# A graph layer with a routed feed-forward: mix additions signalled tile by tile, pair one-hots compared with PSUM numbers and gated on ScalarE

### What is the reference?

```python
xn = _layernorm(x, axis=-1)
x = x + gnn(xn, W, src, dst, edge_weight) + mix(xn[None], Wqkv, Wout, gamma)[0]   # mix ends in a layernorm times gamma
x = x + ffn(_layernorm(x, axis=-1)[None], router_w, w1, w2, w3)[0]

def gnn(x, W, edge_row, edge_col, edge_val):
    support = jnp.matmul(x, W)
    return jax.ops.segment_sum(support[edge_col] * edge_val[:, None], edge_row, num_segments=3125)

def ffn(x, router_w, w1, w2, w3):
    probs = jax.nn.softmax(flat @ router_w.T, axis=-1)
    topk_probs, topk_idx = jax.lax.top_k(probs, 2)
    topk_probs = topk_probs / (jnp.sum(topk_probs, axis=-1, keepdims=True) + 1e-09)
    gates = jnp.einsum('nk,nke->ne', topk_probs, one_hot(topk_idx))
    h = _silu(h1) * h3                      # h1, h3: flat times w1, w3 of every expert
    return jnp.einsum('ne,nec->nc', gates, einsum('neh,ech->nec', h, w2))
```

### What does the change do?

Each of the 25 mix additions increments a new semaphore `x1_added`, and the router's transposes of a group wait for the tiles of that group instead of for one signal after all. ScalarE's order of work is the same up to its exponential: four router copies, the root at `var_ready` 3, and the other copies. The pair one-hots move into `arena`, where experts 5 to 7 will lie, so the loads of those three experts are issued after `pairs_placed` and VectorE's waits on `norm_out` and `x1_out` go. VectorE compares with numbers that lie in PSUM. The product with the gate moves from one GpSimd operation of five tiles to five ScalarE operations of one tile.

```diff
-        lane_hot = [norm_all[0:P, 0:T * L].rearrange("p (t q) -> p t q", q=L),
-                    norm_all[0:P, T * L:2 * T * L].rearrange("p (t q) -> p t q", q=L)]
-        block_hot = [accf[:, k * T * 2 * NBLK:(k + 1) * T * 2 * NBLK].rearrange("p (t f j) -> p t f j", f=2, j=NBLK)
-                     for k in range(2)]
+        hot_at = 5 * EB
+        lane_hot = [arena[0:P, hot_at + k * T * L:hot_at + (k + 1) * T * L].rearrange("p (t q) -> p t q", q=L)
+                    for k in range(2)]
+        hot_at = hot_at + 2 * T * L
+        block_hot = [arena[0:P, hot_at + k * T * 2 * NBLK:hot_at + (k + 1) * T * 2 * NBLK]
+                     .rearrange("p (t f j) -> p t f j", f=2, j=NBLK) for k in range(2)]
...
@@ SyncE
-            sp.wait_ge(x1_ready, 1)
+            sp.wait_ge(x1_added, T)
             sp.dma_start(out_rows[0:SPLIT], accf[0:SPLIT]).then_inc(x1_out, 16)
             sp.dma_start(out_rows[SPLIT:P], accf[SPLIT:P]).then_inc(x1_out, 16)
-            load_expert(5)
-            loaded(2)
-            loaded(3)
             for g in range(T // GB):
                 sp.wait_ge(norm_ready, GB * (g + 1))
...
-            load_expert(6)
-            load_expert(7)
-            for e in range(4, XP):
+            for e in range(2, 5):
+                loaded(e)
+            sp.wait_ge(pairs_placed, 1)
+            for e in range(5, XP):
+                load_expert(e)
+            for e in range(5, XP):
                 loaded(e)
@@ GpSimd
-                    pool.wait_ge(pair_blocks_hot, k * len(pair_tiles) + n + 1)
+                    pool.wait_ge(pair_gated, T * k + at.stop)
                     hot = block_hot[k][:, at, :, :]
                     shape = [P, at.stop - at.start, NBLK]
-                    steps.link(pool.tensor_tensor(hot[:, :, 1, :], hot[:, :, 0, :],
-                                                  gate[:, k, at].unsqueeze(2).broadcast_to(shape), ALU.mult))
                     pool.tensor_tensor(hot[:, :, 0, :], hot[:, :, 0, :],
                                        node_no[:, at].unsqueeze(2).broadcast_to(shape), ALU.mult)\
                         .then_inc(pair_values_hot, 1)
@@ ScalarE
             act.activation(probs, probs, ACT.Exp).then_inc(std_ready, 1)
+
+            for k in range(2):
+                for n, at in enumerate(pair_tiles):
+                    act.wait_ge(pair_blocks_hot, k * len(pair_tiles) + n + 1)
+                    for t in range(at.start, at.stop):
+                        act.activation(block_hot[k][:, t, 1, :], block_hot[k][:, t, 0, :], ACT.Copy,
+                                       scale=gate[:, k, t:t + 1]).then_inc(pair_gated, 1)
@@ TensorE
             def transpose_x1(g):
+                pe.wait_ge(x1_added, min((g + 1) * RP, T))
                 for t in tiles_of(g):
...
-            pe.wait_ge(x1_ready, 1)
             transpose_x1(0)
@@ VectorE
             def add_mix(t0, t1):
                 for t in range(t0, t1):
-                    steps.mark(v.scalar_tensor_tensor(acc_tile(t), Q[:, t * D:(t + 1) * D], rstd[:, t:t + 1], acc_tile(t),
-                                                      ALU.mult, ALU.add))
-                steps.wait()
+                    v.scalar_tensor_tensor(acc_tile(t), Q[:, t * D:(t + 1) * D], rstd[:, t:t + 1], acc_tile(t),
+                                           ALU.mult, ALU.add).then_inc(x1_added, 1)
...
-            dve.sem_inc(x1_ready, 1)
+            dve.wait_ge(x1_added, T)
...
-            dve.wait_ge(norm_out, 16 * 2 * (T // GB))
-            dve.wait_ge(x1_out, 32)
...
-                    v.tensor_tensor(block_hot[k][:, at, 0, :], block_no.unsqueeze(1).broadcast_to([P, n, NBLK]),
+                    v.tensor_tensor(block_hot[k][:, at, 0, :],
+                                    numbers_ps[0:P, 0:NBLK].unsqueeze(1).broadcast_to([P, n, NBLK]),
                                     pair_block[:, k, at].unsqueeze(2).broadcast_to([P, n, NBLK]), ALU.is_equal)\
                      .then_inc(pair_blocks_hot, 1)
-                    v.tensor_tensor(lane_hot[k][:, at, :], lane_row[0:P].unsqueeze(1).broadcast_to([P, n, L]),
+                    v.tensor_tensor(lane_hot[k][:, at, :], numbers_ps[0:P, 0:L].unsqueeze(1).broadcast_to([P, n, L]),
                                     pair_slot[:, k, at].unsqueeze(2).broadcast_to([P, n, L]), ALU.is_equal)\
                      .then_inc(pair_lanes_hot, 1)
```

More of the change, by code:

```diff
@@ L289, in gps_layer_program @@
         rxT = work[:, 7 * TX + 4 * T:7 * TX + 4 * T + 2 * RP * DC * P].rearrange("p (k c n) -> p k c n", k=2, n=P)
-        lane_hot = [norm_all[0:P, 0:T * L].rearrange("p (t q) -> p t q", q=L),
-                    norm_all[0:P, T * L:2 * T * L].rearrange("p (t q) -> p t q", q=L)]
-        block_hot = [accf[:, k * T * 2 * NBLK:(k + 1) * T * 2 * NBLK].rearrange("p (t f j) -> p t f j", f=2, j=NBLK)
-                     for k in range(2)]
+        hot_at = 5 * EB
[4 more added lines that the diff above has]
+                     .rearrange("p (t f j) -> p t f j", f=2, j=NBLK) for k in range(2)]
+        assert hot_at + 2 * T * 2 * NBLK <= XP * EB
         pair_tiles = [slice(t0, min(t0 + PT, T)) for t0 in range(0, T, PT)]
@@ L390, in gps_layer_program @@
         expert_map_ready = sem("expert_map_ready")
-        x1_ready = sem("x1_ready")
+        x1_added = sem("x1_added")
         x1_out = sem("x1_out")
@@ L395, in gps_layer_program @@
         pair_blocks_hot = sem("pair_blocks_hot")
+        pair_gated = sem("pair_gated")
         pair_lanes_hot = sem("pair_lanes_hot")
```

### Where does the old version spend its time?

How to read it: one execution, slowest core, us unless ns; L and a number is a source line. 1 busy time by engine, 2 the same in 40 slices (tenths; PEclk the granted TensorE clock), 3 DMA queues, 4 the chain that set the end, 5 groups by cost and what they waited for, 6 DMA issues and landing times.

```text
span 1332.3 us, 18888 instructions
## 1 busy us (share of the span) xinstructions
PE 1121.9 (84%) x4902; PEld 870.9 (65%) x4903; DVE 761.6 (57%) x1416; ACT 568.2 (43%) x1634; POOL 678.4 (51%) x774
## 2 busy tenths in 40 slices
PE   0888688868878999698777756599999999999996
PEld 0786566647646887587655446467777777777774
DVE  7796879887886888845597785712222222222221
ACT  1846687668865888633243212011111211211121
POOL 0006777677777777777774610623333333333332
PEclk9997899988998999899899975799999999999998
DMA  6202334533355333354735358011122121112221
GB/s 159 78 24 83 104 107 94 102 107 107 96 96 115 107 106 104 103 110 130 279 105 197 87 117 297 9 24 32 31 32 35 33 34 31 31 31 31 33 34 20
DMA packets 46797, 115.12 MB, mean 86 GB/s; under 512 B 11588, under 2 KB 20152, under 8 KB 46603
## 3 DMA queue, kind: packets, MB, share of 16 engines
q0 software_dynamic: 35328, 81.83, 27.1%
q1 hardware_dynamic: 10690, 30.73, 6.9%
q10 hardware_dynamic: 710, 1.75, 0.6%
HBM read 97.20 MB, written 17.07 MB: 86 GB/s over the span
## 4 chain that ended last, share of the span: by engine, by line
PE 62%; DVE 20%; issue 8%; ACT 4%; DMA 2%; POOL 2%; DVEq 1%; POOLq 0%; ACTq 0%
PE ps L1111 20%; PE ps L1126 11%; PE ps L924 10%; PE ps L889 7%; DVE state L1520 5%; PE ps L930 3%; PE ps L1119 3%; DVE arena L1329 2%; PE ps L1073 1%; PE ps L873 1%; DVE arena L1193 1%; PE ps L987 1%; DMA state<-support_table,work 1%; ACT state L689 1%; DVE arena L1327 1%
## 5 line engine op out<-in xcount | busy, mean ns | idle before, releaser
L568 POOL DMA_INDIRECT state<-support_table,work x512 | 488.9, 955 | 278.3 <-issue 106.9
L924 PE MATMUL ps<-state 128*125 128x256 f32 x1024 | 308.2, 408 | 83.4 <-DVE state L1520 40.2
L924 PEld LDWEIGHTS ps<-state 128*125 128x125 f32 x1024 | 188.5, 197 | 161.4 <-issue 80.7
L1520 DVE TENSOR_TENSOR state<-state,ps 125x256 f32 x512 | 213.8, 418 | 125.7 <-PE ps L924 80.8
L1111 PE MATMUL ps<-arena,work 128*128 x896 | 269.4, 453 | 0.8 <-ACT work L630 0.7
L889 PE MATMUL ps<-arena 125*128 125x272 f32 (+3 forms) x850 | 232.1, 397 | 7.5 <-ACT arena L673 4.0
L1111 PEld LDWEIGHTS ps<-arena,work 128*128 128x128 f32 x896 | 166.7, 191 | 79.2 <-issue 3.7
L1619 DVE TENSOR_TENSOR work<-ps,work 128x682 f32<-128x682 f32 x56 | 48.6, 869 | 284.0 <-ACT work L808 284.0
L689 ACT ACTIVATE state<-state,work 128x125 f32<-128x125 f32 x512 | 163.6, 386 | 111.1 <-DVE state L1376 111.0
L670 ACT ACTIVATE arena<-arena 125x136 f32<-125x136 f32 (+3 forms) x425 | 159.5, 391 | 104.4 <-DVE arena L1329 104.1
L889 PEld LDWEIGHTS ps<-arena 125*128 125x128 f32 x850 | 165.4, 198 | 36.3 <-issue 10.2
(11 more groups left out here) (210 smaller groups left out, 986.0 us busy)
## 6 DMA issues: line engine op xcount, KB each, us to landing
arena<-in_w_up SPq DMA_DIRECT2D x32, 341.0 KB, 7.1
state<-support_table,work POOLq DMA_INDIRECT x512, 2.8
arena<-in_w_down SPq DMA_DIRECT2D x16, 384.0 KB, 9.1
support_table<-state SPq DMA_DIRECT2D x5, 560.0 KB
x_out<-state SPq DMA_DIRECT2D x1, 2800.0 KB
norm_table<-state SPq DMA_DIRECT2D x5, 560.0 KB
state<-in_x SPq DMA_DIRECT2D x3, 560.0 KB
state<-in_x ACTq DMA_DIRECT2D x2, 560.0 KB
```

Source lines behind the costliest of these rows:

```text
L568: pool.indirect_dma_start(out=gbuf[:, n % RG, :], out_offset=None, in_=support_table, in_offset=bass.IndirectOffsetOnAxis(ap=gidx[:, n:n + ...
L924: pe.matmul(slot_ps(n), onehot[:, n % RG, :], gbuf[:, n % RG, :], start=True, stop=True)\
L1520: v.tensor_tensor(a, a, slot_ps(n), ALU.add).then_inc(chunk_added, 1)
```

### How fast was the old version?

| | |
|---|---|
| median of 3 runs | 1335.02 us (1334.04 to 1336.4) |
| the profiled execution | 1334.08 us, span 1332.3 us |
| PE busy | 1121.9 us (84%) |
| DVE busy | 761.6 us (57%) |
| POOL busy | 678.4 us (51%) |
| ACT busy | 568.2 us (43%) |
| mean granted TensorE clock | 0.937 of full speed |

### What was predicted before the run?

The routing stage's engines were taken to work in series, so a step saved there ends the kernel earlier by as much. Router, one-hots and loads summed as 1335.0 - 1.0 - 6.2 + 2.0 = 1329.8 us, range 1326.5 to 1332.8.

### What happened to the run time?

The kernel needs nearly the same time, 0.17% less.

| | before | changed |
|---|---|---|
| median of 20 runs each | 1334.06 us (1329.64 to 1336.65) | 1331.49 us (1329.14 to 1335.43) |
| ratio to before, 95% interval | 1 | 0.9983 (0.9975 to 0.9991) |
| span of the profiled execution | 1332.3 us | 1328.3 us |
| DVE busy | 761.6 us | 753.3 us |
| ACT busy | 568.2 us | 579.6 us |

The kernel is faster by 0.17%. The medians differ by 2.6 us; 5.2 us had been forecast.

The account below looks back on a forecast made before the run.

Parts of the forecast that it names:

- the likeliest case: Whole kernel: faster, chance 0.85, beside 0.11 for within 0.2% and 0.04 for slower.
- Router, gain of 1.0 us: Routing stage: TensorE starts some 9 us earlier, root stays at 799.60, matmuls begin near 800.45 instead of 801.44.
- One-hots, gain of 6.2 us: Pair one-hots: ten groups at 1.34 instead of 2.02 us save 6.8, less about 0.6 for longer first hand-over.
- its price for VectorE's two compares: Pair one-hots, per group: about 1.25 us, from the 0.82 us lane compare and a shorter one.
- TensorE's pace: Pair one-hots: TensorE sets the pace at 1.34 us per group, ten groups.
- The gather, loss of 2 us: First block's gather, 2.82 us on quiet queues: sharing with loads of experts 5 to 7 adds about 2 (1 to 4).
- The sum: Whole kernel: 1335.0 - 1.0 - 6.2 + 2.0 = 1329.8 us.
- The way to a slower kernel: First three blocks: late loads hold up gathers and scatters some 5 us each, making 1341 us; slower had chance 0.04.

### Why was the prediction right in direction and put the gain at twice its size?

The kernel became faster, 1331.49 us against 1334.06, a ratio of 0.9983 (0.9975 to 0.9991). The forecast was 1329.8 us from a starting time of 1335.0, a gain of 5.2 us where 2.6 us were measured. The time lies between the forecast bounds of 1326.5 and 1332.8, the direction is right, and the likeliest case, over 0.2% faster, was put too surely at 0.85: the measured gain is 0.17%. The time came nearer to the forecast than the gain did, because the starting time was 1.0 us too high; that is luck.

**Main cause.** The pair one-hots became 5.96 us shorter (22.09 to 16.13 us), because GpSimd's two products no longer set the pace. Either part of the change does most of that alone: VectorE's comparisons with numbers in PSUM, by which the two engines no longer hold each other up (16.34 us with this part only), or the move of one product to ScalarE (17.58 us). The loads of experts 5 to 7, made late because the one-hots now take their place in `arena`, gave 4.18 us of it back: the first block's gather took 7.00 us instead of 2.82.

- **Router, gain of 1.0 us: right, 0.98 us.** The time from the first addition to VectorE's first use of the logits went from 40.71 us (779.77 to 820.48) to 39.73 us (779.33 to 819.06). TensorE did start 9 us earlier, and ScalarE, which runs its program in order, stood 11.24 us at a root whose input follows all additions. The prediction had named this root as the thing that stops the gain. With eight copies ahead of the root instead of four, and nothing else altered, the logits came 8.2 us earlier, counted from the first addition, and the kernel took 1322.16 us, 0.9910 of before. So the missing 8 us lay in that order.
- **One-hots, gain of 6.2 us: near in size (5.96 us), with an incomplete reason and some luck.** The prediction let the gain come from one of GpSimd's two products leaving it, and gave the PSUM numbers no part of their own, though its price for VectorE's two compares, 1.25 us, is that of compares that nothing hinders. With both products on GpSimd and the numbers in PSUM the stage took 16.34 us; with the product on ScalarE and the numbers in SBUF it took 17.58 us. GpSimd's pace had been slow because the compares read two SBUF operands at the same time: the gate product fell from 1.23 to 0.66 us, and two of them took 1.35 us per group. The two parts overlap: alone the PSUM numbers give 5.75 us and ScalarE's product 4.5 us of the 5.96 (22.09 less each stage's time), since TensorE's matmuls are the next limit, and with the numbers in SBUF VectorE's 1.55 us per group is close behind. These are single profiles, and the code of the changed stage itself took 16.13, 16.90 and 17.08 us in three, so a difference of under 1 us between two of them shows nothing. The luck is in TensorE's pace: 1.34 us is the length of ten matmuls that stand by themselves. Without gaps some 80 matmuls took 8.70 us at a granted clock of 1.00, about 1.1 us for ten, and the first 19 took 4.10 us at 0.50, about 2.2 us for ten (estimates from these two windows of the changed kernel). Together the hundred took 13.46 us, which happens to be close to ten times 1.34.
- **The gather, loss of 2 us: the step that missed; it measured 4.18 us.** This term is what made the forecast gain too large, and it came out just past its upper bound of 4 us. The loads (6.55 MB, not 6.7) kept the DMA engines busy through the whole gather, with a share of 1.01 at 371 GB/s. The kernel before with only these loads made late took 1337.78 us against 1334.43, with a gather of 6.64 us; the changed kernel with the loads held until two blocks were gathered took 1326.84 us, with a gather of 2.74 us. The price stood in the trace of the kernel before. There weight loads run beside the gathers of the edges' rows from about 710 to 724 us. Over 700 to 745 us the median of 25 such gathers is 2.8 us, which hides them. From 716 to 724 us the loads took 75.3% of the DMA time, and six gathers had a median of 5.8 us from issue to landing, the slowest 6.8:

```profile
q1 hardware_dynamic: 929, 2.34, 75.3%
...
state<-support_table,work POOLq DMA_INDIRECT x6, 5.8
```

From 726 to 745 us, without loads, eleven gathers had a median of 2.7 us:

```profile
state<-support_table,work POOLq DMA_INDIRECT x11, 2.7
```

So a gather beside such loads takes 3 to 4 us more, where the prediction put 2. The move of the one-hots into `arena`, for which the loads had to be late, saved nothing by itself: from VectorE's first use of the logits to its first compare it took 14.61 us before and 14.60 us after, and in neither did VectorE wait for the stores whose waits the change took away. A kernel with the one-hots left in their old place and the early loads kept was not run.

- **The sum.** With the measured terms it is 0.98 + 5.96 - 4.18 = 2.8 us, against 2.6 us between the medians. The profiled executions differ by 4.0 us in span: 0.44 us of that was there ahead of the additions, and some 0.8 us come after the first expert matmul, where the first block took 6.70 us instead of 7.69 us, at a granted clock of 0.74 instead of 0.64. Both come from one execution each and aren't claimed for the change.
- **The way to a slower kernel, 5 us on each of three blocks: did not happen.** The second and third gathers were stretched too, to 6.3 and 6.0 us, but TensorE did not wait for them: the second block's up matmuls took 4.85 us, before and after, and came right behind the first block's work. Only the first gather has no other work to hide behind.

Two statements of the Trainium skill bear on this. "SBUF — State Buffer", section "SBUF: two separate sides", says that VectorE and GpSimd arbitrate for one port pair as an exclusive lock, which a VectorE instruction takes when it has two SBUF inputs and GpSimd reads SBUF. The traces agree: 0.82 us compares grew to 1.27 us beside a GpSimd product with SBUF numbers and stayed at 0.81 us with PSUM numbers. "DMA: Bandwidth & Descriptors", section "Queues, rings and completion order", says that each DMA engine goes round the queues it has work for and finishes a whole packet before it changes. The gather's 7.00 us beside loads on another queue is in line with that; the runs don't show the packets' order.

### What carries over to other kernels?

A signal given earlier is worth only what every engine behind it can use: follow it through each engine's program to the first instruction that waits for something else, and move that instruction (here the root) before judging the signal. When a buffer moves into space that a load will fill, the load moves too; price it at what it meets there, above all a small transfer that everything waits for. The old trace may already hold the price: look for the same kind of transfer beside the same kind of load, in a window that holds only the stretch where both run, as a median over a longer one hides it. Where VectorE and GpSimd work side by side, reading VectorE's constant operand from PSUM can be worth as much as taking work off GpSimd. Here the numbers already lay in PSUM, and it cost no other engine anything.

### What did the runs show of the hardware that was not expected?

- A PSUM operand cost VectorE nothing here: the compare of 125x280 took 0.45 us with its numbers in SBUF and undisturbed, and 0.44 to 0.45 us with them in PSUM; that of 125x640 took 0.82 and 0.81 us.
- The two engines slow each other in both directions: with SBUF numbers VectorE's 280-element compare took 0.90 us instead of 0.45 while GpSimd's product took 1.23 us instead of 0.66.
- The router runs at a granted clock of 0.50, the 1.2 GHz level, throughout, while TensorE is busy for 30.13 of 31 us with weight loads, transposes and matmuls of 8 columns. The windows of the kernel before:

```profile
789.00:820.00 31.00, 30.13 (x149) 29.91 (x149) 19.66 (x60) 8.72 (x15) 0.00 (x0) 0.50 0.94 324
```

- The same 100 one-hot matmuls, without a gap, took 13.46 us in the changed kernel at a granted clock of 0.84, and 14.41 us at 0.78 in the run with the loads held back. Stages that start at the lower level and rise in the middle differ by about 1 us between executions, as much as the router's gain, so stage times had to be read together with the clock.
